# Two or four buffers for the turned output columns in the expert phase of a convolution, attention and mixture-of-experts kernel

## The edit

The columns of an image go to one of four buffers in place of two, and each buffer has its own semaphore for its store. A copy into the columns of image b therefore waits for the store of image b - 4 in place of image b - 2. The order of each engine's program and the number and size of all copies and transfers are the same as before. Nothing else is touched.

```diff
 OBUF = 4
+CBUF = 4
...
-        cols = [sb(f"f_cols{k}", [P, N]) for k in range(2)]
+        cols = [sb(f"f_cols{k}", [P, N]) for k in range(CBUF)]
...
-        stored, out_stored = ([sem(f"{n}{k}") for k in range(2)] for n in ("e_stored", "f_stored"))
+        stored = [sem(f"e_stored{k}") for k in range(2)]
+        out_stored = [sem(f"f_stored{k}") for k in range(CBUF)]
...
                 sp.wait_ge(s["f_lo_ready"], b + 1)
                 sp.wait_ge(s["f_hi_ready"], b + 1)
-                sp.dma_start(out[b:b + 1].rearrange("o c n -> (o c) n"), cols[b % 2][:]).then_inc(out_stored[b % 2], 16)
+                sp.dma_start(out[b:b + 1].rearrange("o c n -> (o c) n"), cols[b % CBUF][:]).then_inc(out_stored[b % CBUF], 16)
...
             for k in range(2):
                 sp.wait_ge(stored[k], (NBLKS + 1 - k) // 2 * (G * 16))
-                sp.wait_ge(out_stored[k], B // 2 * 16)
+            for k in range(CBUF):
+                sp.wait_ge(out_stored[k], B // CBUF * 16)
...
             eng.wait_ge(s["f_turned"], x + 1)
-            if b >= 2:
-                eng.wait_ge(out_stored[b % 2], b // 2 * 16)
-            copy(cols[b % 2][:].rearrange("c (m p q e) -> c e p m q", p=2, q=W // 2, e=2)[:, e],
+            if b >= CBUF:
+                eng.wait_ge(out_stored[b % CBUF], b // CBUF * 16)
+            copy(cols[b % CBUF][:].rearrange("c (m p q e) -> c e p m q", p=2, q=W // 2, e=2)[:, e],
                  bank(x)[:].rearrange("c (p m q) -> c p m q", p=2, q=W // 2))\
                 .then_inc(s["f_hi_ready" if e else "f_lo_ready"], 1)
```

## The computation

```python
def reference(x, ...):
    x = _L0_conv_ref(x, ...)                       # layer norm, grouped 3x3 convolution, state mixing
    t = _to_tokens(x)                              # [B, N, C], N = 1024 tokens of C = 128
    t = t + _L1_attn_ref(_ln_t(t), ...)            # attention within each image, layer norm
    t = t + _L1_ffn_ref(_ln_t(t), ...)             # below
    return _from_tokens(t, x)                      # t.transpose(0, 2, 1).reshape(B, C, H, W)

def _L1_ffn_ref(h, gate_w, gate_b, w1, b1, w2, b2):
    ...
    idx = jnp.argmax(probs, axis=-1)               # one expert of 8 for each token
    ...                                            # its rows are gathered up to a capacity
    hmid = jax.nn.relu(jnp.einsum('ecd,edf->ecf', buf, w1) + b1[:, None, :])
    ybuf = jnp.einsum('ecf,efd->ecd', hmid, w2) + b2[:, None, :]
    y_tok = ybuf[idx, pos_g] * (prb * kept)[:, None]
    return jnp.nan_to_num(y_tok.reshape(B, L, D), nan=0.0, posinf=10000.0, neginf=-10000.0)
```

## Baseline

| what | value |
|---|---|
| time, median of 3 runs | 2051.3 us (2050.44 to 2053.4) |
| time of the profiled execution | 2051.72 us |
| its span in the trace | 2050.0 us |
| busy share of the span: TensorE, VectorE, ScalarE, GpSimd | 95%, 85%, 62%, 51% |
| TensorE busy from 1740 us to 1800 us, of 60 us | 59.62 us |
| ScalarE busy in that stretch | 45.86 us |
| granted TensorE clock in that stretch | 1.00 |
| mean busy share of the 16 DMA engines in that stretch | 0.83 |
| DMA busy share from 2040 us to 2043 us | 1.01 |

### Profiler output for the unedited kernel

The page is one execution under the profiler, slowest core; times in us unless marked ns, Lnnn a source line. Parts: engine busy times, 40 slices in busy tenths (PEclk is TensorE's granted clock), DMA queues, the critical chain, the costliest instruction groups (busy, mean ns, idle before and its releaser), DMA issues.

```text
span 2050.0 us, 42865 instructions
## 1 busy us (share of the span) xinstructions
PE 1947.4 (95%) x14041; PEld 1687.2 (82%) x14041; DVE 1746.0 (85%) x5645; ACT 1274.2 (62%) x2551; POOL 1036.1 (51%) x1239
## 2 busy tenths in 40 slices
PE   6889999999999999999999999999579999999996
PEld 5668888888888888888888888788469998999895
DVE  2568899999999999998999898899549998999886
ACT  2446666656656666566666665665247777777773
POOL 4122545455554555445554555454527655555554
PEclk8999999999999999999999999999779999999998
DMA  5642334323232222322233322321157788888774
GB/s 135 237 169 45 87 72 95 85 70 73 73 78 58 53 60 67 74 62 53 58 69 74 63 53 56 68 59 40 34 150 202 228 259 252 273 254 275 248 247 151
DMA packets 290958, 244.01 MB, mean 119 GB/s; under 512 B 162575, under 2 KB 242015, under 8 KB 290736
## 3 DMA queue, kind: packets, MB, share of 16 engines
q1 hardware_dynamic: 267200, 187.13, 34.8%
q0 software_dynamic: 17280, 31.84, 4.7%
q10 hardware_dynamic: 6256, 22.30, 2.9%
HBM read 115.92 MB, written 95.56 MB: 103 GB/s over the span
## 4 chain that ended last, share of the span: by engine, by line
PE 83%; DMA 4%; DVE 3%; issue 3%; ACT 2%; POOL 2%; SPq 2%; POOLq 0%; ACTq 0%; DVEq 0%
PE pvp L1291 11%; PE pvp L1297 10%; PE e_yp L1668 10%; PE mxp L1144 6%; PE stp L1263 6%; PE stp L1265 5%; PE work L1197 5%; PE work L1127 4%; DMA out<-f_cols 3%; PE work L1175 3%; PE work L1251 3%; PE work L1239 3%; PE e_hp L1658 3%; PE e_hp L1659 3%; PE e_hp L1660 3%
## 5 line engine op out<-in xcount | busy, mean ns | idle before, releaser
L1480 POOL DMA_INDIRECT token_rows<-res x284 | 305.0, 1074 | 235.1 <-DVE res L1614 165.3
L667 POOL DMA_INDIRECT expert_slots<-rows,slot_i x256 | 325.9, 1273 | 99.0 <-issue 90.6
L904 DVE TENSOR_REDUCE mxs<-mxp 128x1 f32<-128x512 f32 x512 | 338.3, 681 | 33.1 <-PE mxp L1144 32.4
L800 ACT ACTIVATE pT<-stp 128x512 f32<-128x512 f32 x512 | 288.0, 597 | 94.7 <-PE stp L1265 87.0
L1668 PEld LDWEIGHTS e_yp<-w2s,hid 128*128 128x128 f32 x2272 | 294.5, 192 | 19.6 <-ACT hid L1543 0.3
L1668 PE MATMUL e_yp<-w2s,hid 128*128 128x128 f32 x2272 | 300.6, 276 | 0.0
L1291 PEld LDWEIGHTS pvp<-va,pT 128*128 128x128 f32 x2048 | 251.6, 191 | 28.1 <-issue 15.6
L1543 ACT ACTIVATE hid<-e_hp,b1c 128x512 f32<-128x512 f32 x284 | 195.1, 687 | 116.0 <-PE e_hp L1660 108.5
L1291 PE MATMUL pvp<-va,pT 128*128 128x129 f32 x2048 | 264.2, 276 | 0.1
L1297 PE MATMUL pvp<-va,pT 128*128 128x129 f32 x2048 | 262.7, 275 | 0.0
L1297 PEld LDWEIGHTS pvp<-va,pT 128*128 128x128 f32 x2048 | 250.0, 191 | 7.2 <-issue 1.6
(11 more groups left out here) (263 smaller groups left out, 4231.2 us busy)
## 6 DMA issues: line engine op xcount, KB each, us to landing
w1p<-w_parts SPq DMA_DIRECT2D x71, 512.0 KB
expert_slots<-fill ACTq DMA_DIRECT2D x32, 660.0 KB, 4.3
e_rows<-expert_slots SPq DMA_DIRECT2D x71, 264.0 KB, 3.0
w2s<-in_w SPq DMA_DIRECT2D x71, 256.0 KB
xs<-in_x SPq DMA_DIRECT2D x64, 256.0 KB, 4.8
token_rows<-rows SPq DMA_DIRECT2D x32, 512.0 KB, 4.9
f_rows<-token_rows SPq DMA_DIRECT2D x32, 512.0 KB, 6.3
out<-f_cols SPq DMA_DIRECT2D x32, 512.0 KB
```

The lines of the kernel that those rows point to most:

```text
L667: g.indirect_dma_start(out=slots, out_offset=bass.IndirectOffsetOnAxis(ap=slot_i[k][:, t:t + 1], axis=0), in_=rows[k][:, t, :], in_offset= ...
L800: a.activation(pT[j][:, kt, :], stp[kt % 2][:], ACT.Exp).then_inc(s["exp_ready"], 1)
L904: v.reduce_max(mxs[:, qt, n % 2:n % 2 + 1], mxp[n % 2][:], AX).then_inc(s["mx_read"], 1)
L1480: g.indirect_dma_start(out=tokens, out_offset=bass.IndirectOffsetOnAxis(ap=res[n % 2][:, q, TOKEN:TOKEN + 1].bitcast(I32), axis=0), in_=re ...
```

## Forecast, written ahead of the run

The prediction took TensorE to bound the expert phase, slowed at times by a loop through ScalarE. Gains of 5.0 us there and 0.5 us at the end sum to 5.5 us: 2051.3 - 5.5 = 2045.8 us, range 2043.5 to 2049.3 us.

## Timing with the edit

The kernel needs nearly the same time, 0.43% less.

| | before | four buffers |
|---|---|---|
| median of 5 runs each, us | 2051.3 (2042.17 to 2053.59) | 2040.44 (2038.07 to 2044.74) |
| profiled execution, us | 2051.72 | 2043.99 |
| its span, us | 2050.0 | 2042.2 |

The medians are 10.86 us apart. The ratio, taken over all runs, is 0.9957, with a 95% interval of 0.9939 to 0.9975, so the kernel is about 8.8 us faster. That is the forecast direction.

The account below looks back on a forecast made before the run.

Parts of the forecast that it names:

- forecast direction: Whole kernel: faster by over 0.2%, with a chance of 0.70; forecast 2051.3 to 2045.8 us.
- The loop that bounds the phase: Expert phase: TensorE bounds it at 7.222 us a block; ScalarE's copy waits for a store, delaying normalized rows; 5.3 us lost.
- the loads would suffer from earlier stores: Expert phase: earlier stores collide with row and weight loads, 4.7 us more, 2056 us; chance of slower 0.03.
- ScalarE would be late for another reason: Expert phase: half gain, 2 to 3 us of loss stay, 2048 to 2049 us; chance of within 0.2% 0.27.
- The size of the wait: Expert phase, stretch with output: 5.3 us lost over 51 blocks, of which four buffers gain 5.0 us.
- the stated range: Whole kernel: time between 2043.5 and 2049.3 us.
- The end without layers: After the layers: last copy starts 0.54 us late because of a store; 0.5 us counted as gain.

Follow-up runs that it names:

- the six traces with the wait: Three traces of the unchanged two-buffer kernel, two of four buffers with the old wait put back, one with two unused spare buffers; stretches 395.28 to 398.73 us.
- The other trace of the changed kernel: The four-buffer kernel run and traced again, nothing else changed: traced execution 2045.22 us, median 2040.44 us, ratio 0.9956 to the two-buffer kernel.
- the third trace of the kernel before: The unchanged two-buffer kernel, traced once more: execution of 2048.40 us, stretch 398.68 us; ratio against itself 1.0002 over 12 runs.

## Afterwards

### Why the prediction had the direction and the mechanism, but too small a gain

**The main cause.** The kernel is faster because ScalarE's copy into the column buffer no longer waits for the store of two images earlier. With two buffers, SyncE issued that store a median 7.4 us before the copy wanted the buffer (5.8 to 7.7 us in the six traces with the wait), and the store took about as long to land. With the wait put back into the four-buffer kernel, the ratio to the kernel before was 0.9984 (0.9971 to 0.9997) in one session and 0.9998 (0.9986 to 1.0010) in another, against 0.9957 and 0.9956 for the change itself. With two buffers and the store issued one block earlier the gain was all there, at a ratio of 0.9960 (0.9946 to 0.9975). Two more buffers and semaphores that nothing uses gave 0.9998 (0.9984 to 1.0012).

The landing times show why this wait sat on an edge. The first fence is a kernel with the old lead (two buffers in use and two spare), the second the changed kernel, the third the one with two buffers and an earlier store (stores issued from 1645 to 1985 us, us from issue to landing).

```profile
DMA to landing us min/median/max: 6.3/7.4/9.4
```

```profile
DMA to landing us min/median/max: 6.4/7.5/9.3
```

```profile
DMA to landing us min/median/max: 4.5/6.3/6.9
```

A store with a median lead of 7.4 us and a median landing of 7.4 us is often late (8 to 13 times in each of the six traces with the wait). Four buffers add the time of two images, four blocks or some 29 us, and none was late though the stores took as long to land as before. With two buffers and the earlier store none was late in the phase with layers either, at a lead of 15.5 us; there the stores also landed sooner, so the four buffers are what shows the lead by itself.

**The loop that bounds the phase: right.** The prediction said that TensorE bounds the phase at 7.222 us a block, and that the copy's wait delays the normalized rows that TensorE needs. In all three traces without the wait (two of the changed kernel, one with two buffers and the earlier store) neither of them is left. In the first of the three, 51 blocks take 368.22 us, 7.220 us each. The rivals that the loads would suffer from earlier stores, or that ScalarE would be late for another reason, did not appear: with four buffers TensorE was busy for all 60 us from 1680 to 1740 us and from 1860 to 1920 us, where it had 58.92 and 58.68 us before. The other trace of the changed kernel lost 1.4 us, where VectorE waited twice, 4.0 us in all, for scattered rows to land; whether the stores have a part in that is open.

**The size of the wait: the step that failed.** The prediction read 5.3 us of lost time in the phase with output from one trace and counted 5.0 us as the price of the wait. That trace had the smallest loss. From the first turn of finished rows to the last matmuls of layer two, the executions with the wait took 395.28, 395.72, 396.32, 396.34, 398.68 and 398.73 us, and those without it 389.88, 389.88 and 391.30 us. The means are 396.85 and 390.35 us, so the term is about 6.5 us in the traces, and between single executions it ran from 4 to 9 us. The whole times give more: the wait put back into the four-buffer kernel took the ratio from 0.9957 to 0.9984 and to 0.9998, which is 5.5 and 8.4 us. A wait that here ended anywhere from 0 to 3.0 us after the copy was ready has no fixed price, and one trace is one draw.

**What stays open.** With 6.5 us for the wait and 0.4 us for the end (below) the sum would be 2044.4 us, still inside the stated range, so the traces explain only a part of the miss. 6.5 us would be a ratio of about 0.9968, which lies inside the intervals of both measurements of the change (0.9939 to 0.9975 and 0.9940 to 0.9972), but their middles mean some 9 us. The remaining 2 us or so were not found in any trace. They may be scatter, or executions without a trace may lose more to the wait. The start of the stretch does not show them: it came at 1623.07 to 1625.21 us in the three traces without the wait, and at 1615.20 to 1627.25 us in the six with it. But the traces stand poorly for the rest: the two traced executions of the changed kernel took 2043.99 and 2045.22 us, where its median was 2040.44 us. The granted clock does not set the two groups apart either. It was 0.978 in the mean of the 18 executions without the wait and of the 113 with it for which it is known, and their mean times were 2041.5 and 2049.8 us.

**The end without layers: the wait went, its worth is not settled.** The prediction counted 0.5 us there, since the last copy would no longer wait for a store. The wait did go, but in the first pair of traces the load of the last image's rows landed later and nothing was gained. The timelines, before and then after:

```profile
2037.33 0.37 SPq L1429 DMA_DIRECT2D f_rows<-token_rows  x1
...
2041.99 0.69 DVE L1498 COPY f_cols<-e_hp 128x512 f32<-128x512 f32 x1 [11.08 <-DMA out<-f_cols]
```

```profile
2029.58 0.37 SPq L1431 DMA_DIRECT2D f_rows<-token_rows  x1
2030.05 9.35 SPq L1440 DMA_DIRECT2D out<-f_cols  x4
...
2036.32 1.08 PE L1689 MATMUL e_tp<-ident,f_rows 128*128 128x128 f32 x4 [1.38 <-DMA f_rows<-token_rows]
...
2038.30 0.69 DVE L1501 COPY f_cols<-e_hp 128x512 f32<-128x512 f32 x1 [2.62 <-PE e_hp L1689]
```

Before, the turn of the last image began at 2043.55 us, 6.22 us after its load was issued, and the last copy 2.50 us after that turn, at 2046.05 us. After, it is 6.74 us and 1.98 us: 0.52 us lost and 0.52 us gained. From the last matmuls of layer two to the end, the spans have 27.47 us before and 27.42 us after. The other trace of the changed kernel has 6.33 us and 1.98 us with the same order of loads and stores, so the later landing is not a fixed price of the change. From the last matmuls of layer two to the start of the last copy the six executions with the wait took 23.20 to 23.95 us, 23.7 us in the mean, and the two of the changed kernel 23.52 and 23.10 us, 23.3 us in the mean. That is 0.4 us, about the size that was counted, but the ranges overlap.

The Trainium skill ("Trainium Kernel Development and Optimization", Best Practices) advises to double-buffer so that DMA and compute overlap. The runs agree where the store has the lead: two buffers did it with the store a block earlier (389.88 us for the stretch), and did not with the store in the same block (395.28 us).

### What to carry to other kernels

When a buffer of a store is short, compare two numbers from the trace: how long before its next use the store is issued, and how long stores take to land there, at their longest and not at their median. If the two are close, the loss changes from execution to execution, so read it from several traces before you price it. More lead by an earlier issue, where the program's order allows it, bought the same here as more buffers, and costs no memory.

### What the runs showed of the hardware

The landing time of equal stores of 512 KB varied by about half within one execution: 6.3 to 9.4 us in the kernel with spare buffers, 6.6 to 10.5 us in the third trace of the kernel before, with the DMA engines at 0.80 from 1645 to 1985 us. With the store issued one block earlier in SyncE's order they took 4.5 to 6.9 us, with the DMA engines at 0.85.

The same kernel also starts at a different pace. The matmul that reads the key flags of the second image began at 100.78 us in the first trace of the kernel before and at 93.00 us in the second, in executions of 2051.72 and 2041.04 us. The windows of the two, from 20 to 40 us (PEclk is the third column from the end):

```profile
20.00:40.00 20.00, 15.08 (x81) 13.86 (x81) 4.48 (x23) 3.72 (x8) 14.58 (x41) 0.83 0.73 238
```

```profile
20.00:40.00 20.00, 16.95 (x97) 14.80 (x97) 3.14 (x16) 4.29 (x10) 12.29 (x37) 1.00 0.59 182
```

The granted clock over those 20 us was 0.83, part of it at the lower of the two levels (0.50 from 38 to 40 us), in the one, and 1.00 in the other, and more matmuls were done; in the 20 us ahead TensorE had been busy for 7.26 us in the one and 9.91 us in the other. That alone does not decide it: in the second trace of the changed kernel it had been busy for 9.90 us, and the clock then was 0.78. The Trainium skill ("TensorE: Matmul & The Clock Gate", What's actually happening) says that the point at which the clock rises varies with where a kernel's first matmul falls. These rows agree as far as one kernel had two clocks in the same stretch; that the place of the first matmul made the difference is not shown by any run here. How much of the 7.8 us between 93.00 and 100.78 us the clock makes up was not measured.
